# A graph kernel in batches of five steps: empty steps at the front, a full last batch

## The diff under test

The steps are numbered from -4, so that there are 590 and each of the 118 batches holds five. The four new steps come first in each layer; they are given group 0 and window 0, but the shift that is subtracted from the destinations is taken from the window number before it is clamped, so that no edge falls inside their window. The number of the step after which a slot of the ring is free grows by 4 (`t.ends`). In the last batch all five steps now exist, so the program holds their instructions.

```diff
-STEPS = GROUPS + WINDOWS - 1
-BATCHES = -(-STEPS // NG)
+REAL = GROUPS + WINDOWS - 1
+BATCHES = -(-REAL // NG)
+STEPS = BATCHES * NG
+FRONT = STEPS - REAL
...
-            pool.iota(step_no_i[:, :], [[P, KC]], base=0, channel_multiplier=1).then_inc(numbered, 1)
+            pool.iota(step_no_i[:, :], [[P, KC]], base=-FRONT, channel_multiplier=1).then_inc(numbered, 1)
...
             def place_steps():
                 step(dve.tensor_tensor(win_f[:, :], step_no[:, :], group_f[:, :], ALU.subtract))
+                step(dve.tensor_scalar(shift[:, :], win_f[:, :], float(P), None, ALU.mult))
                 step(dve.tensor_scalar(win_f[:, :], win_f[:, :], float(WINDOWS - 1), 0.0, ALU.min, ALU.max))
                 step(dve.tensor_copy(win_i[:, :], win_f[:, :]), False)
-                step(dve.tensor_scalar(shift[:, :], win_f[:, :], float(P), None, ALU.mult), False)
                 step(dve.tensor_scalar(need[:, :], group_f[:, :], float(GROUPS - 1), 1.0, ALU.min, ALU.add), False)
-                step(dve.tensor_scalar(t.ends, ends_at[0:1, :], 1.0, None, ALU.add))
+                step(dve.tensor_scalar(t.ends, ends_at[0:1, :], float(FRONT + 1), None, ALU.add))
```

## What the kernel has to compute

```python
# layer 0; layer 1 is alike, with 8 heads and without edge attributes
xl = (x @ Wl + bl).reshape(n, HEADS, C)
xr = (x @ Wr + br).reshape(n, HEADS, C)
ee = (eattr @ We).reshape(-1, HEADS, C)
msg = xl[src_a] + xr[dst_a] + ee
score = jnp.einsum('ehc,hc->eh', jax.nn.leaky_relu(msg, NEG_SLOPE), att)
smax = jax.ops.segment_max(score, dst_a, num_segments=n)
ex = jnp.exp(score - smax[dst_a])
denom = jax.ops.segment_sum(ex, dst_a, num_segments=n)
alpha = ex / (denom[dst_a] + 1e-16)
out = jax.ops.segment_sum(alpha[:, :, None] * xl[src_a], dst_a, num_segments=n)
# around each layer
h = jnp.maximum(_layernorm(x, axis=-1), 0.0)
x = x + layer(h, ...)
```

## Baseline

| what | us |
|---|---|
| median of 3 runs | 4346.19 (4346.17 to 4351.22) |
| profiled execution, its own time | 4358.33 |
| profiled execution, span of the profile | 4356.5 |
| TensorE busy | 3300.3 (76%) |
| VectorE busy | 3164.6 (73%) |
| GpSimd busy | 3128.3 (72%) |
| ScalarE busy | 2624.8 (60%) |
| layer 0: first gather of the main loop to the last landing, about | 97 to 2102 |
| layer 1: the same, about | 2272 to 4298 |

### Profiler output for the unedited kernel

One profiled execution on the slowest core, in us unless ns is written; L12 is line 12 of the kernel. 1 busy time (PEld: TensorE's weight loads), 2 busy tenths in 40 slices (PEclk: granted clock), 3 DMA queues, 4 the chain that ended last, 5 costly groups with the idle time before them and its releaser, 6 DMA issues. The chain is left out here.

```text
span 4356.5 us, 102831 instructions
## 1 busy us (share of the span) xinstructions
PE 3300.3 (76%) x22379; PEld 2877.7 (66%) x22380; DVE 3164.6 (73%) x9853; ACT 2624.8 (60%) x7737; POOL 3128.3 (72%) x3298
## 2 busy tenths in 40 slices
PE   5999999999999999999746666666666666666664
PEld 4888888888888888888645555555555555555553
DVE  5998888888888888888855655565556556556556
ACT  4666666666666666666256666666666666666662
POOL 3777777777777777777427777777777777777774
PEclk8999999999999999999767777778778778778776
DMA  5454444444444444444332222222222222222223
GB/s 118 117 119 112 115 113 113 115 113 113 115 112 113 114 113 113 115 113 112 92 103 60 60 59 60 59 59 60 59 59 60 59 59 60 59 59 60 60 59 85
DMA packets 457602, 383.06 MB, mean 88 GB/s; under 512 B 303823, under 2 KB 402738, under 8 KB 457094
## 3 DMA queue, kind: packets, MB, share of 16 engines
q0 software_dynamic: 104000, 225.69, 23.8%
q1 hardware_dynamic: 346470, 148.71, 13.5%
q10 hardware_dynamic: 6880, 6.42, 0.5%
HBM read 366.39 MB, written 14.15 MB: 87 GB/s over the span
## 5 line engine op out<-in xcount | busy, mean ns | idle before, releaser
L766 POOL DMA_INDIRECT ring<-table,src_k x3203 | 3041.4, 950 | 987.8 <-issue 931.6
L943 PE MATMUL gatv_msg<-we,gatv_attrT 128*128 128x132 f32 x3516 | 714.4, 285 | 22.3 <-issue 5.7
L985 PE MATMUL gatv_agg<-gatv_val,gatv_hot 128*128 128x201 f32 x3516 | 707.6, 337 | 24.7 <-DVE acc L1216 22.4
L945 PE MATMUL gatv_msg<-xr,gatv_hotT 128*128 x3516 | 688.8, 278 | 0.0
L985 PE MATMUL gat_agg<-gat_val,gat_hot 128*128 128x144 f32 x3516 | 687.1, 344 | 2.2 <-DVE acc L1216 2.2
L870 ACT ACTIVATE gat_hotT<-gat_hotT_ps 128x384 bf16<-128x384 f32 x586 | 281.7, 481 | 568.9 <-PE gat_hotT_ps L920 568.4
L985 PEld LDWEIGHTS gat_agg<-gat_val,gat_hot 128*128 128x128 f32 x3516 | 618.8, 244 | 6.4 <-issue 3.0
L852 ACT ACTIVATE gat_hot<-iota,gat_place 128x128 f32<-128x128 f32 x1758 | 573.6, 390 | 62.4 <-PE gat_agg L985 58.4
L985 PEld LDWEIGHTS gatv_agg<-gatv_val,gatv_hot 128*128 128x128 f32 x3516 | 584.3, 192 | 34.7 <-issue 33.8
L943 PEld LDWEIGHTS gatv_msg<-we,gatv_attrT 128*128 128x128 f32 x3516 | 534.8, 191 | 81.9 <-issue 75.9
L852 ACT ACTIVATE gatv_hot<-iota,gatv_place 128x128 f32<-128x128 f32 x1758 | 572.1, 390 | 6.9 <-DVE gatv_attrT L1027 4.0
(11 more groups left out here) (295 smaller groups left out, 5389.4 us busy)
## 6 DMA issues: line engine op xcount, KB each, us to landing
gatv_attrT<-in_attrT SPq DMA_DIRECT2D x586, 96.0 KB
gatv_val<-in_attr SPq DMA_DIRECT2D x586, 96.0 KB
ring<-table,src_k POOLq DMA_INDIRECT x3224
gat_res<-resets_r SPq DMA_DIRECT2D x118, 60.5 KB
gatv_res<-resets_r SPq DMA_DIRECT2D x118, 30.2 KB
own<-table SPq DMA_DIRECT2D x1, 3332.0 KB, 15.6
m_own<-table SPq DMA_DIRECT2D x7, 462.0 KB, 6.7
out<-f_res SPq DMA_DIRECT2D x6, 448.0 KB, 3.3
```

The lines of the kernel that those rows point to most:

```text
L766: pool.indirect_dma_start(rows[:, at:at + RW], None, lay.table, bass.IndirectOffsetOnAxis(t.src_k[:, group * GS + j:group * GS + j + 1], 0 ...
L943: pe.matmul(out, attrT[q][:, j * P:(j + 1) * P], t.we[:, :, :].rearrange("k h r -> k (h r)"), start=True, stop=False)
L945: ins = pe.matmul(out, turned_hot[:, j * P:(j + 1) * P], dst, start=False, stop=True)
L985: ins = pe.matmul(agg[q % 2][:, 0:VW], hot[c.slot][:, s, :], val[c.slot][:, s, :], start=j == 0, stop=j == GS - 1)
```

## On the chip

The kernel needs nearly the same time, 0.20% more.

| | median us | runs | ratio to before (95%) |
|---|---|---|---|
| before | 4348.64 | 11 | |
| after | 4358.87 | 11 | 1.0020 (1.0012 to 1.0027) |

The kernel became slower by 0.20%, that is by 8.7 us (5.2 to 11.7) by the ratio; the two medians themselves lie 10.2 us apart. On the time that stood in front of the prediction, 4346.19 us, the ratio gives 4354.9 us.

The account below looks back on a forecast made before the run. The prediction took GpSimd's gathers, one every 1.26 us, to set the time of both layers. A 12.3 us wait in layer 0 less 8 us from two shorter tails gave +4.3 us: 4350.5 us, between 4343 and 4358.

Parts of the forecast that it names:

- The wait at the start of layer 0: Start of layer 0: GpSimd waits longer for free ring slots, released by steps 4 and 5; +12.3 us.
- No such wait in layer 1: Layer 1: the later release of ring slots was expected to hold GpSimd up nowhere; no time added.
- The added steps cost nothing by themselves: Both layers: four more steps each cost nothing by themselves, since the other engines follow GpSimd.
- The tail of layer 1: End of layer 1: last batch scored sooner, some 11 us saved, less 7.1 us for four more sums; -4 us.
- The tail of layer 0: End of layer 0: estimated the same as the end of layer 1, as having the same form; -4 us.
- The sum: Whole kernel: 12.3 us of wait less 8 us from both tails; +4.3 us, 0.1%.
- the strongest way to a slower kernel: Both tails: four sums and fuller last batches eat the whole gain, leaving 12.3 us, 4358.5 us; slower was given 0.20.
- the likeliest case: Whole kernel: time within 0.2% of before, chance 0.69; faster by over 0.2% had 0.11, slower 0.20.

## Afterwards

### Why the prediction was nearly right

**The main cause of the outcome.** GpSimd sets the time of both layers with its gathers, one every 1.26 us. At the start of layer 0 it runs ahead until the ring of 16 slots is full, and then waits until the step that used group 0 last has been weighed. With four empty steps in front, that is step 4 and not step 0, and the idle time before group 16 grew from 3.96 to 13.99 us, with 2.18 us more before group 17: 11.7 us in the trace. GpSimd makes up hardly any of this loss, since its later gathers follow at the same pace: from group 17 to the last gather of layer 0 it took 1953.2 us in the trace with the change in layer 1 alone, which hasn't the long wait, and 1951.8 to 1952.3 us in the three traces that have it. Shown by itself: with only the release moved four steps later and no step added, the kernel took 4361.87 us against 4348.56, a ratio of 1.0029 (1.0019 to 1.0040). The whole change measured 1.0020 (1.0012 to 1.0027).

**The wait at the start of layer 0, forecast at 12.3 us.** Right in place, mechanism and size. It was read from the rows of before alone: when VectorE weighs steps 4 and 5, and how long after such an operation GpSimd starts its gather. The trace after shows 11.7 us, the one with the later release alone 11.1 us.

**No such wait in layer 1.** Right, though the prediction gave no reason. Moving the release there four steps made no wait for VectorE longer than 0.3 us. The traces show why the layers differ. In layer 0 six groups are gathered ahead of the loop (`EARLY`), so that 30 gathers of the loop fill the ring, 37 us after the first of them, and step 4 is weighed only at about 50 us. In layer 1 one group is gathered ahead (`NEXT`) and 45 gathers fit: group 16 is due at about 58 us, and step 4 has been weighed at 44.6 us (both with the later release alone).

**The added steps cost nothing by themselves.** Right as far as it could be tested: with the change in layer 1 alone, where it makes no wait, four more steps ran and the kernel took 4346.39 us, a ratio of 0.9995 (0.9986 to 1.0004). That time has the shorter tail in it, so it doesn't show by itself that the steps are free; but from the first to the last gather of layer 1 it took 2021.6 and 2021.8 us in the two traces with four more steps there, and 2021.1 and 2021.6 us in two without (2024.0 in the trace before, whose gathers were slower).

**The tail of layer 1, forecast 4 us shorter.** Right in sign and mechanism, a little small. The forecast was some 11 us saved by scoring the last step sooner, less 7.1 us for four more sums; with the whole change it was 10.2 us less 3.1. From the last gather to the last sum it took 25.6 to 25.8 us in the three kernels whose last batch holds one step, and 21.0 and 18.7 us in the two with five. The last batch is scored as its last row lands. The four added sums were forecast at 1.78 us each, the length of one in a stretch with a granted clock of 0.55. With the whole change the first and the last of the batch's five sums were added 3.5 us apart, 0.88 us a sum; with the change in layer 1 alone 4.6 us apart. These sums run at the granted clock of the moment, as the windows of that stretch show, first for the whole change and then for layer 1 alone (length in us; busy time and count of PE, PEld, DVE, ACT and POOL; granted clock; DMA share; GB/s):

```profile
4315.80:4320.50 4.70, 4.05 (x30) 3.60 (x29) 3.19 (x10) 0.00 (x0) 0.00 (x0) 1.00 0.01 2
```

```profile
4303.30:4310.30 7.00, 6.34 (x30) 6.15 (x30) 3.65 (x11) 0.00 (x0) 0.00 (x0) 0.63 0.01 2
```

At 1.00, the upper level of 2.4 GHz, the same 30 matmuls are through in less time than at 0.63, a mix of both levels.

**The tail of layer 0, forecast 4 us shorter like that of layer 1.** This is the term that was mis-sized. The prediction took it over because the tail of layer 0 "has the same form". It hasn't. The last gather, the last scores, the first of the scans that find the last batch's maxima, and the last sum, before:

```profile
2099.02 0.94 POOL L766 DMA_INDIRECT ring<-table,src_k  x1 [0.31 <-issue]
...
2107.60 0.54 DVE L1083 TENSOR_REDUCE gatv_score<-gatv_msg 128x12 f32<-128x396 f32 x1
...
2118.34 0.40 DVE L1111 TENSOR_TENSOR_SCAN gatv_fwd<-gatv_res,gatv_mx 60x128 f32<-60x128 f32 x1
...
2127.86 0.37 DVE L1216 TENSOR_TENSOR acc<-gatv_agg,acc 128x201 f32 x1 [1.05 <-PE gatv_agg L985]
```

And after:

```profile
2107.23 0.94 POOL L768 DMA_INDIRECT ring<-table,src_k  x1 [0.30 <-issue]
...
2116.60 0.56 DVE L1085 TENSOR_REDUCE gatv_score<-gatv_msg 128x12 f32<-128x396 f32 x1
...
2117.82 0.40 DVE L1113 TENSOR_TENSOR_SCAN gatv_fwd<-gatv_res,gatv_mx 60x128 f32<-60x128 f32 x1
...
2133.61 0.37 DVE L1218 TENSOR_TENSOR acc<-gatv_agg,acc 128x201 f32 x1 [0.66 <-PE gatv_agg L987]
```

In layer 0 each step is scored by itself, so the lone last step was scored no later than the last of five: 8.6 us after the last gather before, 9.4 us after. What comes sooner is the scan, 10.6 us after the last gather instead of 19.3, and from there to the last sum it takes 15.8 us instead of 9.5. So 8.7 us are saved and 6.3 us are spent, which leaves 2.5 us.

This remainder depends on the granted clock of the execution. The three kernels with a lone last step took 26.2, 28.8 and 31.1 us from the last gather to the last sum, the two with a full last batch 26.3 and 26.4. The second half of that stretch with a lone last step, first in the kernel with the change in layer 1 alone (26.2 us), then in the one with the later release alone (31.1 us):

```profile
2109.00:2123.00 14.00, 10.79 (x58) 8.44 (x56) 11.10 (x39) 1.67 (x8) 0.00 (x0) 1.00 0.00 1
```

```profile
2120.00:2136.80 16.80, 14.07 (x56) 11.09 (x55) 10.29 (x37) 1.68 (x8) 0.00 (x0) 0.75 0.00 0
```

The two with a full last batch had 0.75 and 0.76 there. Against the lone step at 0.75 the full batch saves 4.7 us, against the one at 1.00 nothing; there is one trace of each.

Part of it was lost again between the layers: from the last sum of layer 0 to the first gather of layer 1 it took 146.1 and 146.2 us with a full last batch and 144.1 to 144.7 us without. The full batch isn't needed for most of that loss. The first 52 us of this stretch, before, after, and with the change in layer 1 alone, whose layer 0 is as before:

```profile
2128.20:2180.20 52.00, 28.07 (x151) 24.90 (x151) 45.48 (x59) 8.39 (x17) 23.79 (x14) 0.62 0.54 133
```

```profile
2134.00:2186.00 52.00, 33.46 (x151) 30.70 (x151) 41.15 (x57) 8.32 (x16) 22.92 (x14) 0.53 0.55 133
```

```profile
2123.00:2175.00 52.00, 33.47 (x151) 30.70 (x151) 41.15 (x58) 8.28 (x16) 22.91 (x14) 0.51 0.55 133
```

At 0.53 and 0.51, near the lower level of 1.2 GHz, the same 151 matmuls keep TensorE busy for 33.5 us instead of 28.1, and GpSimd begins its last operation of that part 33.1 us after the last sum instead of 31.8. That is 1.3 of the 1.9 us that the whole change lost there. Why the clock was lower there was not tried. Put together, the full last batch of layer 0 bought about 0.6 us in the traces of before and after (2.5 us of tail less 1.9 us behind it) and 2.7 us in those of the later release alone and of layer 0 alone, where 4 were forecast. The times can't tell it from nothing: the change in layer 0 alone took 4359.98 us (ratio 1.0028, 1.0018 to 1.0039), the later release alone 4361.87 us (1.0029, 1.0019 to 1.0040).

**The sum.** Forecast +4.3 us, measured +8.7 us (5.2 to 11.7). The wait held, the two tails gave back about 3.9 us (12.6 us for the later release alone, less 8.7) and not 8; that difference of two times is rough, since their intervals overlap. The outcome lies between the forecast and the case that the prediction called the strongest way to a slower kernel, in which the tails give nothing back and the 12.3 us stand alone. The predicted range of 4343 to 4358 holds the 4354.9 us that the ratio gives because it was wide enough for half of the tails' gain to be missing; the likeliest case, within 0.2%, stands exactly on its edge.

**How the bound was found.** The Trainium skill ("Perfetto Trace Analysis", section "Identifying the Most-Contended Engine") takes the engine with the highest occupancy, by plain busy share for VectorE and GpSimd. Here VectorE shows 73% and GpSimd 72%, and that doesn't tell them apart. What tells them apart is the idle time of GpSimd: some 0.30 us ahead of nearly each of 3203 gathers, ended by nothing visible and alike in all five traces. While it gathers, GpSimd is busy for 950 ns of each 1.26 us, 75%, and that is its steady pace here.

### What to carry to other kernels

Padding at the front of this pipeline wasn't free, because a producer runs ahead through a ring: each empty step that the consumer took first delayed the release of the first slots, and since the producer sets the pace, its wait at the first wrap of the ring was not made up. Before moving empty work from the back to the front, compare the time at which the producer fills the ring with the time at which the consumer releases the first slot, for each stage by itself. Here layer 1, whose wrap came some 13 us later than the shifted release, bore the shift without a wait, and layer 0, which already waited 3.66 us beyond the ordinary gap, took all of it. And a saving read from the tail of one stage should not be carried over to another before its own rows have been read: layer 0, scored step by step, saved 2.5 us of tail in the traces of before and after, where layer 1 saved 7.1.

### What was not expected of the hardware

The tails, stretches of 20 to 30 us in which TensorE and VectorE hand small pieces to each other, took 26.2 to 31.1 us for the same steps at the end of layer 0, with a granted clock of 1.00 against 0.75 over the second half of it. And the gathers took 950 ns each in the trace before and 947 in that of the later release alone, whose loop has the same code: 3041.4 against 3034.8 us over 3203 gathers, nearly as much as the change itself. With one trace of each kernel it isn't shown whether that lies in the execution or in the kernel.
